# Layer 3's weight and mask loaded as 32-wide squares, and its masked sum turned by VectorE's block transpose in place of two TensorE transposes

**Trace summary.** The page is one execution under the profiler, slowest core; times in us unless marked ns, Lnnn a source line. Parts: engine busy times, 40 slices in busy tenths (PEclk is TensorE's granted clock), DMA queues, the critical chain, the costliest instruction groups (busy, mean ns, idle before and its releaser), DMA issues.

```text
span 64.8 us, 1076 instructions
## 1 busy us (share of the span) xinstructions
PE 60.7 (94%) x288; PEld 48.9 (75%) x288; DVE 48.1 (74%) x97; ACT 37.8 (58%) x74; POOL 28.9 (45%) x34
## 2 busy tenths in 40 slices
PE   5987999999999999999999999999999999999930
PEld 2316888888888888888888888888888888889920
DVE  0135376887699587399999979979899947898660
ACT  0283366699987973997779644466444853453000
POOL 4711459368758577877555950000007193004000
PEclk9999999999999999999999999999999999999999
DMA  0499999999779900000000000000000000000224
GB/s 0 83 276 365 241 357 337 334 301 290 98 254 379 314 26 0 0 10 0 0 0 0 0 0 0 0 0 0 10 0 0 0 0 0 0 0 0 81 95 147
DMA packets 8438, 6.48 MB, mean 100 GB/s; under 512 B 1265, under 2 KB 7026, under 8 KB 8434
## 3 DMA queue, kind: packets, MB, share of 16 engines
q1 hardware_dynamic: 7552, 5.51, 29.4%
q0 software_dynamic: 160, 0.52, 2.2%
q10 hardware_dynamic: 722, 0.40, 2.0%
HBM read 5.91 MB, written 0.52 MB: 99 GB/s over the span
## 4 chain that ended last, share of the span: by engine, by line
PE 85%; DMA 6%; DVE 4%; issue 1%; DVEq 0%
PE up_ps L680 9%; PE gate_ps L683 8%; PE up_ps L686 8%; PE up_ps L683 8%; PE gate_ps L680 8%; PE gate_ps L686 8%; PE acc_ps L697 7%; PE acc_ps L699 7%; PE acc_ps L696 7%; DMA b_nat<-in_L_cond_Bs 6%; DVE out_sb L548 2%; PE gate_ps L750 2%; DVE x2T L593 1%; PE up_ps L632 1%; PE gate_ps L612 1%; PE up_ps L731 1%
## 5 line engine op out<-in xcount | busy, mean ns | idle before, releaser
L303 POOL TENSOR_TENSOR w_lo<-w_raw,w_hi 128x512 fp32r<-128x512 f32 x15 | 19.4, 1293 | 10.9 <-ACT w_hi L377 7.8
L406 ACT ACTIVATE gelu_g<-gate_ps 128x512 f32<-128x512 f32 x24 | 14.3, 599 | 14.9 <-PE gate_ps L686 14.2
L542 DVE TENSOR_TENSOR h_lo<-up_ps,h_hi 128x512 fp32r<-128x512 f32 x23 | 15.7, 681 | 0.2
L534 DVE SCALAR_TENSOR_TENSOR up_ps<-up_ps,route_w,gelu_g 128x512 f32<-128x512 f32 x15 | 11.4, 757 | 5.5 <-PE up_ps L686 5.2
L399 ACT ACTIVATE h_hi<-up_ps 128x512 fp32r<-128x512 f32 x23 | 13.7, 595 | 0.6 <-DVE up_ps L532 0.6
L680 PE MATMUL up_ps<-x_hi,w_hi 128*128 128x512 f32 x24 | 9.3, 394 | 0.0
L683 PE MATMUL gate_ps<-x_hi,w_lo 128*128 128x512 f32 x24 | 9.2, 390 | 0.0
L686 PE MATMUL up_ps<-x_lo,w_hi 128*128 128x512 f32 x24 | 9.2, 390 | 0.0
L683 PE MATMUL up_ps<-x_hi,w_lo 128*128 128x512 f32 x24 | 9.2, 389 | 0.0
L680 PE MATMUL gate_ps<-x_hi,w_hi 128*128 128x512 f32 x22 | 8.6, 390 | 0.0
L686 PE MATMUL gate_ps<-x_lo,w_hi 128*128 128x512 f32 x22 | 8.6, 389 | 0.0
(11 more groups left out here) (127 smaller groups left out, 82.5 us busy)
## 6 DMA issues: line engine op xcount, KB each, us to landing
w_raw<-in_L_cond_skill_gate SPq DMA_DIRECT2D x4, 256.0 KB, 4.5
w_raw<-in_L_cond_skill_up SPq DMA_DIRECT2D x4, 256.0 KB, 4.8
w_raw<-in_L_cond_skill_down SPq DMA_DIRECT2D x4, 256.0 KB, 5.2
gw<-in_L_cond_weight SPq DMA_DIRECT2D x2, 512.0 KB, 5.9
x_nat<-in_x SPq DMA_DIRECT2D x2, 256.0 KB, 4.7
w_raw<-in_L_cond_shared_gate POOLq DMA_DIRECT2D x1, 256.0 KB, 4.6
w_raw<-in_L_cond_shared_down SPq DMA_DIRECT2D x1, 256.0 KB, 4.9
w_raw<-in_L_cond_shared_up POOLq DMA_DIRECT2D x1, 256.0 KB, 5.4
```

Of the source, the lines that this page charges most:

```text
L303: nc.gpsimd.tensor_tensor(w_lo[:, ws, m], w_raw[:, ws, m], w_hi[:, ws, m].bitcast(F32), ALU.subtract).then_inc(w_lo_ready, 1)
L406: nc.scalar.activation(gelu_g[:, s % GELUS], gate_ps[s % GATES][:], ACT.Gelu_apprx_tanh) \
L534: nc.vector.scalar_tensor_tensor(up[:], up[:], route_w[:, b, k - 1:k], gelu_g[:, s % GELUS], ALU.mult, ALU.mult).then_inc(h_ready, 1)
L542: nc.vector.tensor_tensor(h_lo[:, s % H_SLOTS], up_ps[s % UPS][:], h_hi[:, s % H_SLOTS].bitcast(F32), ALU.subtract).then_inc(h_lo_ready, 1)
```

**Starting point.**

- time, median of 3 runs: 66.57 us (66.56 to 66.58)
- profiled execution, its own time: 66.63 us
- its span: 64.8 us
- granted TensorE clock, mean: 1.00
- busy: PE, PEld, DVE, ACT, POOL: 94%, 75%, 74%, 58%, 45% of the span
- chain that ended last: PE 85%, DMA 6%, DVE 4%, issue 1%
- DMA packets: 8438, 6.48 MB; under 512 B 1265
- DMA share and GB/s, 2.5 to 4.0 us: 0.84, 161
- a load of a 512 KB weight, issue to landing: 5.9 us
- a load of a 256 KB gate matrix, issue to landing: 4.5 us

**Task.**

```python
# layer 0: x = x + x W0(cond)^T + b0         layer 1: x = x + two chosen experts + shared MLP
def _L2_cond_ref(x, y, weight, mask, bias):        # _L3_cond_ref is the same
    masked_w = weight * mask[None, :, :]           # [8, 128, 128]
    w_bot = jnp.einsum('bg,got->bot', y, masked_w)
    return jnp.einsum('bnt,bot->bno', x, w_bot) + bias
...
x = x + _L2_cond_ref(x, cond_8, ...)
x = x + _L3_cond_ref(x, cond_8, ...)
```

**Modification.** Layer 3's weight and mask are loaded so that each 32x32 square stands, unturned, at the mirrored place: four loads each, one for each group of 32 partitions, in pieces of 128 bytes instead of 512. The mask's loads of layer 3 move behind the experts of row 1. VectorE's transpose turns each 32x32 square in place, which with the mirrored places is the whole 128x128 transpose; a VectorE addition of the identity follows. The two TensorE transposes and the ScalarE copy out of PSUM go; GpSimd adds the identity to layer 2 alone. The x2T addition of row 0 moves from step 19 to 21.

```diff
-    MASK_AT, X2_AT, FOLD_AT, W23_AT, OUT0_AT = 18, 19, 20, 22, 23
+    MASK_AT, TURN_AT, FOLD_AT, X2_AT, W23_AT, OUT0_AT = 18, 19, 20, 21, 22, 23
...
-            for layer, (w, m) in enumerate([(w_l2, mask_l2), (w_l3, mask_l3)]):
-                sp.dma_start(mask_nat[:, layer, 0], m).then_inc(mask_in, 16)
-                sp.dma_start(gw[:, layer], w.rearrange("g o t -> o g t")).then_inc(gw_in, 16)
+            sp.dma_start(mask_nat[:, 0, 0], mask_l2).then_inc(mask_in, 16)
+            sp.dma_start(gw[:, 0], w_l2.rearrange("g o t -> o g t")).then_inc(gw_in, 16)
+            w3_q = w_l3.rearrange("g (i a) (j b) -> j a (g i) b", i=QD, j=QD)
+            mask3_q = mask_l3.rearrange("(i a) (j b) -> j a i b", i=QD, j=QD)
+            for j in range(QD):
+                sp.dma_start(gw[j * SQ:(j + 1) * SQ, 1].rearrange("a g (i b) -> a (g i) b", i=QD), w3_q[j]) \
+                    .then_inc(gw_in, 16)
...
             fetch_experts(1)
+            for j in range(QD):
+                sp.dma_start(mask_nat[j * SQ:(j + 1) * SQ, 1, 0].rearrange("a (i b) -> a i b", i=QD), mask3_q[j]) \
+                    .then_inc(mask_in, 16)
...
-                    nc.gpsimd.tensor_tensor(wres[:].rearrange("p l b t -> p (l b) t"),
-                                            wmask[:].rearrange("p l b t -> p (l b) t"),
-                                            ident[:].rearrange("p (a t) -> p a t", a=1).to_broadcast([P, 2 * B, P]),
+                    nc.gpsimd.tensor_tensor(wres[:], wmask[:, 0],
+                                            ident[:].rearrange("p (a t) -> p a t", a=1).to_broadcast([P, B, P]),
                                             ALU.add).then_inc(wres_ready, 1)
...
-                if s == FOLD_AT:
-                    act.wait_ge(a3_ps_ready, 1)
-                    nc.scalar.activation(a3T[:].rearrange("p b t -> p (b t)"), fold_ps[:, 0:B * P], ACT.Copy) \
-                        .then_inc(a3_ready, 1)
...
-                    dve.wait_ge(gw_in, 32)
+                    dve.wait_ge(gw_in, (1 + QD) * 16)
...
+                if s == TURN_AT:
+                    dve.wait_ge(wmask_ready, 1)
+                    nc.vector.transpose(a3_turned[:].rearrange("p b o -> p (b o)"),
+                                        wmask[:, 1].rearrange("p b t -> p (b t)")).then_inc(a3_turned_ready, 1)
+                if s == FOLD_AT:
+
+                    dve.wait_ge(a3_turned_ready, 1)
+                    nc.vector.tensor_tensor(a3T[:], a3_turned[:],
+                                            ident[:].rearrange("p (a t) -> p a t", a=1).to_broadcast([P, B, P]),
+                                            ALU.add).then_inc(a3_ready, 1)
...
-                if s == FOLD_AT:
+                if s == W23_AT:
                     pe.wait_ge(wres_ready, 1)
-                    for b in range(B):
-                        last = nc.tensor.transpose(fold_ps[:, b * P:(b + 1) * P], wres[:, 1, b], ident[:])
-                    last.then_inc(a3_ps_ready, 1)
-                if s == W23_AT:
                     pe.wait_ge(a3_ready, 1)
                     for b in range(B):
-                        mm(fold_ps[:, (B + b) * P:(B + b + 1) * P], wres[:, 0, b], a3T[:, b], start=True, stop=True)
+                        mm(fold_ps[:, (B + b) * P:(B + b + 1) * P], wres[:, b], a3T[:, b], start=True, stop=True)
```

More of the change, by code:

```diff
@@ L61, in cond_resid_kernel @@
     Q = P // BL
+    SQ = 32
+    QD = P // SQ
     def weight_set(b, k):
@@ L117, in cond_resid_kernel @@
         wmask = sb("wmask", [P, 2, B, P])
-        wres = sb("wres", [P, 2, B, P])
+        wres = sb("wres", [P, B, P])
+        a3_turned = sb("a3_turned", [P, B, P])
         a3T = sb("a3T", [P, B, P])
@@ L207, in cond_resid_kernel @@
         wres_ready = sem("wres_ready")
-        a3_ps_ready = sem("a3_ps_ready")
+        a3_turned_ready = sem("a3_turned_ready")
         a3_ready = sem("a3_ready")
@@ L572, in _ @@
                 if s == MASK_AT:
-                    dve.wait_ge(mask_in, 32)
+                    dve.wait_ge(mask_in, (1 + QD) * 16)
                     dve.wait_ge(wsum_step, B * E)
```

**Forecast.** TensorE was taken to set the pace, running from matmul to matmul, with the chain of waits 85% PE. Removing the transposes gave 66.57 - 0.23 = 66.34 us, with a range of 66.25 to 66.95.

**Effect.** The edit hardly moved the run time (-0.44%).

| | before | after |
|---|---|---|
| ratio of the times, with its 95% interval | 1 | 0.9956 (0.9939 to 0.9972) |
| times, us | 66.48 to 66.58 | 66.19, 66.24, 66.35; with the late start told of below 68.11, 68.37, 68.41 |
| stretch from step 2's gate product to the last output addition, us | 50.70 | 50.42 |
| DMA packets, of these under 512 B | 8438, 1265 | 11990, 5969 |
| own time of the profiled execution, us | 66.63 | 68.41 |

The kernel became about 0.29 us faster (0.9956 of 66.57 is 66.28 us; the interval gives 66.16 to 66.38).

What follows compares the result with a forecast made beforehand.

Steps and rivals of the forecast that it cites:

- The gain: Step 20 on TensorE: without the pair of transposes, 0.68 us between up and down matmuls becomes 0.45, saving 0.23 us.
- VectorE's new work: Steps 19 and 20: a transpose and an addition over 128x256, about 0.4 us each; the 0.68 us x2T moves to step 21.
- Layer 3's turned matrix: VectorE's result a3T: predicted to stand at about 52.7 us instead of 51.7.
- GpSimd's last operation for the bias: Last of GpSimd's three operations (0.93, 0.40, 0.75): ends near 55.0 us, ahead of its matmul at about 55.5; no TensorE wait.
- the price of a 128-byte packet: Layer 3 loads: about 20 ns each, so 256 packets on each of 16 engines take about 5 us, against under 2 before.
- the path of the delay: Loads behind the small packets: everything comes some 3.5 us later, because the packets occupy the DMA engines for about 5 us.
- the forecast's margin: Next expert's gate, landed near 20.1 us before and needed at 24.09: still fits, narrowly, when some 3.5 us later.
- The danger named: The load: 4096 packets of 128 bytes for 1024 of 512 delay everything behind by some 3.5 us; slower overall 0.20.
- The strongest way to slower: Packets of 35 ns or more: weights 7 us late, stalls in steps 6 to 8, TensorE waits 1 to 2 us, about 68 us.

**Why the forecast of the time held, and which step of it did not.**

**The main cause.** The kernel became about 0.29 us faster because TensorE, which goes from matmul to matmul without idle time in this part, no longer makes two transposes. The two transposes put back into the changed kernel lengthened the stretch from step 2 to the last output addition from 50.42 to 50.69 us (50.70 in the kernel before); left out of the kernel before, with nothing else changed, they shortened it from 50.70 to 50.41.

**The gain was forecast as 0.23 us; on the stretch it was 0.27 to 0.29.** The forecast counted the place of the transposes alone: 0.68 us from the last up product to the second down product, where two ordinary matmuls take 0.45. That is what was measured. The rest lies in the matmuls behind: the last up product of step 22 is the 16th start after the second down product of step 20, and comes 3.67 us later before (51.28 to 54.95) and 3.63 after (53.09 to 56.72). The three traces of kernels with the two transposes have 3.65 to 3.67 us there, the five without them 3.63; what lengthens these matmuls is not shown. The term was right and a little too small; 66.34 us were forecast, and the ratio of 0.9956 gives 66.28.

**VectorE's new work fits.** The forecast gave VectorE about 0.4 us each for the transpose and the addition; they took 0.44 and 0.42. Layer 3's turned matrix, which was to be ready near 52.7, was ready at 54.77, which without the 2.04 us late start of that execution is 52.73. GpSimd's last operation for the bias was to end near 55.0, ahead of its matmul at 55.5. GpSimd and PE in the timelines after:

```profile
56.34 0.75 POOL L361 TENSOR_TENSOR terms_lo<-bias_terms,terms_hi 128x256 fp32r<-128x256 f32 x1
...
57.51 0.28 PE L806 MATMUL misc_ps<-terms_lo,ones_r 128*128 128x256 f32 x1
```

It ended at 57.09, 0.42 us ahead of the matmul at 57.51: TensorE did not wait for it.

The Trainium skill, page "VectorE: DVE Perf Modes", section "The three transpose paths", says that VectorE turns 32x32 blocks each for itself and not a whole 128x128 matrix. The trace shows one operation over 128x256, 0.44 us, and not which blocks it turned. The loads make the whole transpose of it, by putting each square at the mirrored place.

**The step that failed is the price of a 128-byte packet, and with it the path of the delay.** The forecast put 20 ns on each such packet, so that layer 3's weight in squares would hold each DMA engine for 5 us instead of under 2, and everything behind it would come 3.5 us later. A 128-byte packet took 13 ns. The SyncE queue's line (packets, MB, their time as a share of 16 engines over the window) in a window with small packets alone, from 14.8 to 17.8 us of the kernel with layer 2's weight in squares as well, and in one with 512-byte packets, from 13 to 14 us of the changed kernel:

```profile
q1 hardware_dynamic: 3997, 0.50, 106.2%
```

```profile
q1 hardware_dynamic: 644, 0.32, 113.4%
```

1.062 x 16 x 3 us are 51.0 us for 3997 packets, 13 ns each; 1.134 x 16 x 1 us are 18.1 us for 644, 28 ns each. So the weight's squares took 256 x 13 ns, 3.3 us of each engine, where its rows took 64 x 28 ns, 1.8 us: 1.5 us more and not over 3. The stretch from which the 20 ns were read, 2.5 to 4.0 us of the kernel before, has 665 packets of several sizes, 479 of them under 512 bytes, so its share and bytes give no price for one size.

The delay of the issue came all the same (row 1's first gate was issued 3.84 us later), and that it is near the forecast 3.5 us is luck: the loads behind the squares waited because SyncE was held while it issued these four, for 6.70 us (0.54 for the one load before). With twice the small packets it was held for 7.46 us, the gate was issued only 0.35 us later still, and the kernel took 66.28 us. What holds the issue stays open: from 16 to 18 us of the changed kernel the engines were busy for a share of 0.45 only, so it wasn't their packets alone. The landing of that gate, on which the forecast's margin rests, came only about 2 us later: at 22.2 to 22.7 us in the three traces with layer 3's squares and no other change to the loads, at 19.3 to 20.8 in the three with rows.

The Trainium skill, page "DMA: Bandwidth & Descriptors", section "Specifications", names 512 bytes as the least transfer for the full rate. The trace agrees in direction: these two windows moved 168 GB/s with the small packets and 324 GB/s with 512-byte ones. In this kernel it cost no time.

**The danger named was real, but farther off.** The strongest way to slower was that packets of 35 ns or more bring the weights 7 us late, which stalls VectorE and ScalarE and makes TensorE wait 1 to 2 us. With the loads alone put into the kernel before, its time didn't move (ratio 0.9994, 0.9982 to 1.0005): the gate landed near 22.7 us, and ScalarE was ready for it at 24.1, counted without the late start of that execution. With row 1's experts held back until the gelu of step 7, ScalarE waited 2.89 us for the first of them and the stretch grew by 1.66 us. In the kernel before ScalarE is idle for 1.13 us before the gelu of step 8:

```profile
25.85 0.60 ACT L406 ACTIVATE gelu_g<-gate_ps 128x512 f32<-128x512 f32 x1 [1.13 <-PE gate_ps L686]
```

Of the 2.89 us about that much was hidden, and most of the rest was paid. The forecast's range up to 66.95 us allowed for a part of this, which did not occur.

**What to carry to other kernels.**

Where one engine runs without a gap, work taken out of its stream is worth its full time, provided that the engine that takes it over has idle time in the same steps and hands its result on before the matmul that reads it. Price a load by when its last byte is needed, not by its bandwidth: here a load that was issued almost 4 us later and landed about 2 us later cost nothing, because its first user came later still. Don't read the price of one packet from a stretch that mixes packets of several sizes; read it from one that holds a single size. And ask of a late load whether its packets or its issue made it late: here the issue did, and with twice the small packets it hardly grew.

**What the runs showed of the hardware.**

- Two 128x128 float32 transposes between matmuls of 128x512 cost 0.23 us where they stand, and the 16 matmul starts behind them come 0.02 to 0.04 us later (3.67 us with them in the kernel before, 3.65 with them put back, 3.63 without).
- A 128-byte packet took about 13 ns of a DMA engine's time and a 512-byte packet about 28 ns, in windows that hold one size. SyncE was held for 5.83 to 6.70 us at the issue of four loads of 1024 such small packets, and for 7.46 us at eight.
- VectorE's transpose of 128x256 float32 took 0.44 us, an addition of that shape 0.42.
